# Unread products on TensorE between the stages of a four-layer transformer kernel, and one in each step of its last two attentions

## The edit

A helper issues products of the identity with a constant tile into a PSUM bank that nothing reads before it is written again; nobody waits for them. They are put at the start of both attentions and once in each of their steps, twice in each step of every front, before and in the bias loop of layer 1, and before the expert loops of layers 0 and 2, where a new semaphore, raised by GpSimd after all but six of its scatters, starts them. One product of 512 columns is two records of the profile.

```diff
+        self.nearly = sem("nearly")
...
+        def keep_busy(pe, place, count, columns=BANK):
+
+            for _ in range(count):
+                pe.matmul(bank[place][:, 0:columns], ident[:, :], first[:, 0:columns], start=True, stop=True)
+
...
@@ attn2_pe
             pe.wait_ge(loads.l2, 16 * 5)
+            keep_busy(pe, 7, 4)
...
                     ins.then_inc(s.s_ps, 1)
+                keep_busy(pe, 7, 1, 308)
                 if within(n, 1, NG + 1):
                     pe.wait_ge(s.v_sb, n)
                     pe.wait_ge(s.pt_sb, n)
...
@@ attn3_pe
             phase_start(pe, PH3X)
+            keep_busy(pe, 6, 12)
             pe.wait_ge(s.zeroed, 2)
...
                 if within(n, 2, N3 + 2):
+                    keep_busy(pe, 6, 1, 256)
                     pe.wait_ge(s.probs, n - 1)
                     turn_probs(n - 2, u, 0)
...
@@ front_pe
             def front(n, u):
+                keep_busy(pe, 4, 1)
                 if within(n, 0, NG - 1):
                     turn(n + 1, 1 - u)
+                keep_busy(pe, 4, 1)
                 if f.ranks:
                     pe.wait_ge(s.xt_sb, n + 1)
...
@@ ffn_pe
             if f.biased:
+                keep_busy(pe, 4, 12)
                 def bias(n, u):
+                    keep_busy(pe, 4, 1)
                     if within(n, 0, NG):
                         pe.wait_ge(s.gb, n + 1)
...
@@ sorted_front_pool
                                             tokens[:, b, :], None).then_inc(loads.scattered, 16)
+                    if c == f.ranks * NB - 7:
+                        pool.sem_inc(const.nearly, 1)
...
@@ sorted0_pe
+            pe.wait_ge(const.nearly, 1 + f.layer // 2)
+            keep_busy(pe, 7, 7)
             turn(0, 0)
...
@@ sorted2_pe
+            pe.wait_ge(const.nearly, 1 + f.layer // 2)
+            keep_busy(pe, 0, 7)
             turn(0, 0)
```

## The computation

```python
def L0_xattn(x, c): # 8 heads of 64 (L1_xattn: 16 heads)
    q, k, v = split(x @ Wq), split(c @ Wk), split(c @ Wv)
    return merge(softmax(q @ k.T * 64 ** -0.5) @ v) @ Wo + bo
def L0_ffn(x): # 8 experts 128 -> 512 -> 128, two chosen, capacity 1024
    y = relu(disp @ w1 + b1) @ w2 + b2
    return sum(gate * y[topi, pos_c])
def L1_ffn(x): # 8 experts 128 -> 128 -> 128, two chosen
    h = gelu(x[st] @ w_in[e] + b_in[e])
    return scatter_add(st, (h @ w_out[e] + b_out[e]) * p)
def L2_xattn(x, c): # one head of 128
    q, k, v = x @ Wq + bq, c @ Wk + bk, c @ Wv + bv
    return softmax(q @ k.T / sqrt(128)) @ v
def L2_ffn(x): # 8 experts, the one of the largest probability
    a, g = split(x @ w1[e])
    return (silu(a) * g) @ w2[e] * max_prob
def L3_xattn(c, x, mask): # latents x attend to context and latents, 2 heads, q and k normed
    kv = concat([ln(c) @ Wkv.T, ln(x) @ Wlkv.T])
    return softmax(where(mask, qn @ kn.T, -max)) @ v @ Wo.T + bo
def L3_ffn(x): # 128 -> 384 -> 128
    return (silu(x @ wg.T) * (x @ wu.T)) @ wd.T
```

## Where the time went without the edit

| | before |
|---|---|
| time, median of 3 runs | 1610.32 us (1609.44 to 1611.91) |
| the profiled execution | 1611.05 us, span 1609.1 us |
| TensorE busy | 1296.7 us, 81% |
| DVE busy | 868.6 us, 54% |
| ScalarE busy | 700.6 us, 44% |
| GpSimd busy | 408.4 us, 25% |
| chain that ended last | PE 65%, DVE 12%, POOL 8%, issue 6% |
| mean granted clock of TensorE | 0.864 |

### Profiler output for the unedited kernel

The page is one execution under the profiler, slowest core; times in us unless marked ns, Lnnn a source line. Parts: engine busy times, 40 slices in busy tenths (PEclk is TensorE's granted clock), DMA queues, the critical chain, the costliest instruction groups (busy, mean ns, idle before and its releaser), DMA issues.

```text
span 1609.1 us, 26695 instructions
## 1 busy us (share of the span) xinstructions
PE 1296.7 (81%) x7807; PEld 1033.0 (64%) x7808; DVE 868.6 (54%) x2396; ACT 700.6 (44%) x1677; POOL 408.4 (25%) x577
## 2 busy tenths in 40 slices
PE   7999952629997999999996899887319994787488
PEld 6999851416776999999986566555206662565346
DVE  4888765310103777777776376657402323776543
ACT  4666621214443666666662234343103332666331
POOL 1111025770003333333312000022250004665200
PEclk9999956558998999999996599977559996999679
DMA  8200010122321000000004000000021110000001
GB/s 204 86 0 0 0 40 26 40 102 83 108 85 30 14 12 11 13 13 11 11 4 164 0 9 7 3 1 24 11 90 53 41 41 23 16 15 7 1 14 39
DMA packets 56611, 58.56 MB, mean 36 GB/s; under 512 B 12673, under 2 KB 46513, under 8 KB 55409
## 3 DMA queue, kind: packets, MB, share of 16 engines
q1 hardware_dynamic: 50411, 45.26, 9.3%
q0 software_dynamic: 6144, 12.60, 2.7%
HBM read 35.98 MB, written 21.86 MB: 36 GB/s over the span
## 4 chain that ended last, share of the span: by engine, by line
PE 65%; DVE 12%; POOL 8%; issue 6%; ACT 4%; DMA 2%; DVEq 1%; POOLq 1%; SPq 0%; ACTq 0%
PE banks L375 13%; PE banks L483 7%; PE banks L498 6%; POOL slots_x L1674 5%; PE banks L1495 5%; PE banks L1956 4%; PE banks L1838 4%; PE banks L1848 4%; PE banks L1503 4%; PE banks L524 3%; PE banks L510 3%; PE banks L1974 2%; PE banks L1352 2%; ACT sb_raw L1141 1%; DVE sb_X L2087 1%
## 5 line engine op out<-in xcount | busy, mean ns | idle before, releaser
L375 PE MATMUL banks<-sb_ctxT,sb_fold 96*128 (+1 forms) x1536 | 250.3, 299 | 9.6 <-POOLq L285 9.0
L375 PEld LDWEIGHTS banks<-sb_ctxT,sb_fold 96*128 96x128 f32 x1536 | 217.0, 194 | 10.7 <-POOLq L285 9.2
L483 PE MATMUL banks<-sb_work 128*128 128x128 f32 x960 | 136.0, 278 | 2.0 <-issue 1.8
L317 POOL TENSOR_TENSOR sb_ve<-sb_mv,sb_epss 128x1 f32<-128x1 f32 (+1 forms) x104 | 20.6, 198 | 453.3 <-DVE sb_mv L312 453.3
L579 ACT COPY sb_work<-banks 128x256 f32<-128x256 f32 (+1 forms) x160 | 78.2, 489 | 106.2 <-PE banks L510 103.5
L483 PEld LDWEIGHTS banks<-sb_work 128*128 128x128 f32 x960 | 119.9, 191 | 4.8 <-issue 2.1
L1503 PEld LDWEIGHTS banks<-sb_w,sb_hid 128*128 128x128 f32 x704 | 88.7, 192 | 40.3 <-issue 26.3
L1674 POOL DMA_INDIRECT slots_x<-sb_xall,sb_raw x96 | 93.2, 970 | 82.5 <-DVE sb_raw L1753 29.4
L1495 PE MATMUL banks<-sb_xall,sb_w 128*128 (+1 forms) x224 | 111.5, 617 | 2.1 <-DVE sb_X L2060 1.2
L2087 DVE SCALAR_TENSOR_TENSOR sb_X<-banks,sb_gates,sb_X 128x128 f32 (+1 forms) x256 | 82.4, 349 | 43.7 <-PE banks L1503 29.2
L674 DVE TENSOR_REDUCE sb_top<-banks 128x6 f32<-128x462 f32 (+1 forms) x160 | 85.7, 535 | 35.1 <-PE banks L498 35.0
(11 more groups left out here) (247 smaller groups left out, 2701.6 us busy)
## 6 DMA issues: line engine op xcount, KB each, us to landing
slots_x<-sb_w SPq DMA_DIRECT2D x4, 1024.0 KB, 13.5
sb_w<-in_L_w SPq DMA_DIRECT2D x16, 256.0 KB, 3.1
sb_score<-slots_x SPq DMA_DIRECT2D x16, 256.0 KB, 2.7
slots_y<-sb_silu SPq DMA_DIRECT2D x16, 256.0 KB, 2.3
sb_raw<-in_L_w SPq DMA_DIRECT2D x1, 4096.0 KB, 14.2
sb_score<-slots_x SPq DMA_DIRECT2D x39, 64.0 KB, 1.8
slots_y<-sb_silu SPq DMA_DIRECT2D x39, 64.0 KB, 1.5
sb_fold<-in_L_w SPq DMA_DIRECT2D x1, 2048.0 KB, 19.0
```

The costliest lines, as they stand in the source:

```text
L375: ins = pe.matmul(dst[:, 2 * i * S2:2 * (i + 1) * S2], fold_w[:, (h + i) * P:(h + i + 1) * P], ctxT[:, ds(first_seq * S2, 2 * S2)], start= ...
L483: ins = pe.matmul(bank[7][:, 0:D], probsT[:, i * P:(i + 1) * P], vals[:, i * P:(i + 1) * P], start=(i == 0), stop=(i == a.wide // P - 1))
```

## A guess before measuring

TensorE was taken to bound most of the kernel, at half clock in the stage changes. Gains of 4.5, 2, 3, 3 and 8 us less 4 for the fronts made about 17 us: 1593 us, range 1578 to 1606.

## Measured

The edit hardly moved the run time (+0.15%).

The changed kernel takes 1612.72 us (median; 1609.38 to 1616.24) against 1609.89 us of the kernel before on the same chip. The ratio is 1.0015, 95% interval 1.0008 to 1.0021: hardly any difference, and that one to the slower side, where about 17 us less were forecast. The profiled execution has a span of 1610.7 us, against 1609.1.

The account below looks back on a forecast made before the run.

Parts of the forecast that it names:

- The cost of the fronts: Four feed-forward fronts: two more products a step, 1.7 us at full clock beside steps of about 2.9; 4 us charged in all.
- The bias loop of layer 1: Layer 1's feed-forward, 26.9 us from first transposes to first expert product: falls by about 4.5 us at the lifted clock.
- The first expert product of layer 1: Layer 1's feed-forward, right after the bias loop: half clock before, to fall by 2 us.
- The start of layer 0's experts: Expert loop of layer 0's sorted feed-forward: first 8 records take 6.04 us against 3.4 at full clock, so minus 3 us.
- The start of layer 3's feed-forward: Layer 3's feed-forward start: 13.54 us against 10.3 at full clock, so minus 3 us.
- The attentions of layers 2 and 3: Last two attentions: regain cold starts and clock dips, about 8 us together; their extra product mostly fills a wait.
- The start of layer 2's experts: Layer 2's expert loop: no gain at the start, since the third load comes late.

## Looking back

### Why the forecast of a faster kernel was wrong

The forecast was 1593 us, about 17 us faster; the kernel takes 1612.72 us, at a ratio of 1.0015 (1.0008 to 1.0021) slightly slower. The main cause is the two unread products in each step of the four fronts. With these alone removed from the change the kernel takes 1604.22 us, a ratio of 0.9964 to the kernel before, so they cost about 8 us of 1610, net of the gain at layer 3's start, which needs them; with these alone added to the kernel before it takes 1620.22 us, ratio 1.0064.

The lengthened fronts are over half of the miss and not all of it: without them the kernel is still 11 us above the forecast. The forecast's terms add up to 16.5 us saved, and the span grew by 1.6. Of the 18.1 us between, 10.3 are the fronts (14.3 instead of 4, with 0.9 of the products behind one of them), 3 the start of layer 0's experts, 2 the first expert product of layer 1, 1.7 the start of layer 2's experts, 1.0 the two attentions and 0.7 small differences elsewhere; the bias loop and layer 3's start gave 0.6 more than forecast.

- **The cost of the fronts: the step that failed.** It was put at 4 us in all, beside two products of 0.86 us at full clock and steps of about 2.9 us; the step's own work was not added to them, and the price at half clock, 1.9 us a product, was not charged to the steps before the clock rises. The intervals of the timelines give 4.2, 4.1, 4.0 and 2.0 us, 14.3 together, of which 0.9 in layer 1 belongs to the twelve products behind the front. At full clock TensorE needs 0.43 us for the transposes, 0.87 and 0.95 for the two products and 0.80 for the logits, 3.05 us a step with no idle time; before, its half-clock work took 2.46 us in steps where DVE was ahead, and the steps were 2.7 to 2.8 us in the mean. The excess at full clock is the smaller part in layers 0 and 2: in the first three fronts the five steps at full clock cost 1.2 to 1.5 us a front, the two steps before them, which run at half clock at first, 1.3 to 2.5 (one of 4.58 us in layer 0), and the end of the front 0.5 to 0.6. With one product a step instead of two, the fronts of layers 0, 2 and 3 are back within 0.5 us of their old length; that of layer 1 isn't, as its clock rose two steps later and its steps took 4.16 us until then.
- **The bias loop of layer 1: right.** Forecast 4.5 us less, measured 5.0 (26.9 to 21.9). The twelve products before it ended 0.9 us after the gates were due, about 10.3 us behind the end of the front. With the fronts' products removed the loop still takes 21.9 us, so the twelve and the one in each of its steps lift its clock by themselves; which of the two would do is not shown. The twelve then take 13.4 us instead of 11.4 and end 2.8 later than the old start of the loop.
- **The first expert product of layer 1: wrong.** It was to lose 2 us and takes 3.78 us as before: TensorE waits 1.23 us for DVE after the bias loop, and the product runs at half clock. The granted clock is 1.00 up to the end of the loop and 0.54 in the mean of the wait, so it fell almost as the wait began. The length of the wait alone doesn't explain it, since in layer 3's attention the clock stayed at 1.00 through waits of 1.30 us; the cause stays open.
- **The start of layer 0's experts: wrong.** 3 us were expected and nothing came (6.15 us against 6.04). The seven products end 6.2 us before the tokens arrive, and the clock falls in that wait. With fourteen, which fill it, the same records take 3.67 us and the stage is 2.9 us shorter: the mechanism was sound, the number of products too small.
- **The start of layer 3's feed-forward: right.** 3.1 us less (13.4 to 10.3), with no wait between the front's last product and the first real one. The front pays 2.0 of it, and it is the front's products that bring it: without them the same stretch takes 12.8 us.
- **The attentions of layers 2 and 3: right in sum.** Forecast 8, measured 4.9 + 2.1. In layer 2 the loop's extra product fits into the wait for DVE, which shrinks from about 1.1 to 0.7 us a step, and the clock's mean rises from 0.85 to 0.97. In layer 3 the first real products behind the twelve run at full clock (1.56 us where it was 2.93), but then comes a wait of 4.4 us for DVE and the next ones run at half clock again, so part of the start's gain is missing.
- **The start of layer 2's experts: nearly right.** No gain was expected because the third load comes late. It came out 1.7 us later: the third load came 0.4 us later after the first, and the product behind it ran partly at half clock (3.03 us instead of 1.98). The seven products began 21.7 us ahead of the last scatter, not some 8: the signal that should leave six scatters open came when GpSimd had just done its 14th of 32. After them TensorE waited 18.0 us, so they warmed nothing.

The timeline of the changed kernel around that signal:

```profile
1176.22 0.96 POOL L1688 DMA_INDIRECT slots_x<-sb_xall,sb_raw  x1 [0.30 <-issue]
1177.27 2.07 PE L310 MATMUL banks<-sb_first,sb_ident 128*128 128x512 f32 x2 [27.35 <-POOLq L1691]
1177.48 0.96 POOL L1688 DMA_INDIRECT slots_x<-sb_xall,sb_raw  x1 [0.30 <-issue]
```

On the clock, the Trainium skill, "TensorE: Matmul & The Clock Gate", Part 1, says that TensorE's clock is set by how busy the engine has been recently, at 1.2 or 2.4 GHz. This case's traces show the two levels, 0.50 in the front of layer 1 before and 0.93 with the unread products, and the fall to half behind the waits of 6.2 and 4.4 us. But time busy, as the profile counts it, does not by itself bring the clock up: in that front before it stood at 0.50 with TensorE busy 17.17 us of 20. On the early signal, the Trainium skill, "Advanced Engine Details and Errata", section Sequencer and Instruction Queues, says that a sequencer pushes engine instructions into a queue and executes control instructions itself. The trace fits this: the increment that stands behind scatter 26 in the program took effect right behind scatter 14.

### What to carry to other kernels

Unread products that hold TensorE's clock up have to fit into waits and to reach up to the next real product: the bias loop and two starts of experts here gained 3 to 5 us where they did (one of the starts only with fourteen products instead of seven), and the product behind a wait of 4 to 6 us (once 1.2 us) ran at half clock all the same. In a loop, add the unread products to the step's own work at full clock and compare with the step as it is now, wait by wait; if TensorE has no idle time left, the loop is slower although the clock doubled. Charge the steps before the clock rises at their price at half clock. One product a step may do what two do, as in three of the four fronts here. A higher mean clock (0.864 to 0.920 here) says nothing about the time.

### What the runs showed of the hardware that was not expected

- A semaphore increment that GpSimd's program has behind an indirect DMA is not ordered behind that DMA: it came 12 scatters early, at 1177.27 us, where scatters run every 1.26 us.
- The length of a wait alone doesn't say whether the clock falls. In layer 1 it was at half behind a wait of 1.23 us (3.78 us for four records that take 1.72 at full clock), having fallen almost as the wait began (0.54 in its mean). In layer 3's attention it stayed at 1.00 through waits of 1.30 us, and in layer 0's front with one product a step it survived waits of 0.82 and 0.99 us (the next transposes took 0.66 and 0.65 us).
- TensorE can be busy without a break at half clock: in the bias loop before, it was busy 15.9 us of the 16 from 892 to 908 us, at a granted clock of 0.50, with instructions whose weights are 128 x 8 and 8 x 128.
- The same front code found the clock up in its first step in layer 0 and only in the third such step in layer 1, with one product a step. Until it rose, each step cost 4.16 us.
